# VectorE's spread stage and the next block's first one-hot moved ahead of the search of the next but one block's first tile

## The chip, the cores and the metric

The kernel runs on one core of a Trainium2 chip, in one launch. The metric is the device time in microseconds (us); it takes 1964.5 us, the median of three runs.

## What is computed

Input x has 8192 rows of 128 numbers. A feed-forward step is applied, then an attention-like mixing step over running sums, then the same feed-forward step with the same weights, each on normalised rows and each added to x. The feed-forward step is the one that the change touches:

```python
q = (hidden_states @ w_queries.T).reshape(b, t, 2, h, n)
sim = jnp.einsum('btphn,hkpn->pbthk', q, keys)          # 2 x 4 heads x 128 keys a row
sx, ix = jax.lax.top_k(sim[0], k)                       # k = 8
sy, iy = jax.lax.top_k(sim[1], k)
all_scores = (sx[..., :, None] + sy[..., None, :]).reshape(b, t, h, k * k)
all_idx = (ix[..., :, None] * nk + iy[..., None, :]).reshape(b, t, h, k * k)
scores, pos = jax.lax.top_k(all_scores, k)
indices = jnp.take_along_axis(all_idx, pos, axis=-1)
de = down_embed[indices]
ue = up_embed[indices]
ew = jnp.einsum('btd,bthkd->bthk', hidden_states, de)
ew = jax.nn.silu(ew) * jax.nn.softmax(scores, axis=-1)
experts_states = jnp.einsum('bthk,bthkd->btd', ew, ue)
mlp = jax.nn.silu(hidden_states @ w_gate.T) * (hidden_states @ w_up.T) @ w_down.T
return mlp + experts_states
```

Nothing is gathered. The kernel computes the products of every row with all 2048 experts, and multiplies them by a table of weights that is zero but for the 32 chosen ones; the expert index is written as a high part b and a low part a, and the table is a product of two one-hot matrices.

## The kernel before

**Blocks and tiles.** A tile is 128 rows, a block 4 tiles. Each of the two feed-forward phases has 16 blocks. Each engine runs its own program, in its order; engines wait for each other on semaphores only. A body with number n holds work of three blocks: the weights, gates and expert products of block n, the searches of block n+1 (tiles 1 to 3), and the first search of block n+2. Its flags are `cur` (n is a real block), `nxt` (n+1 is one) and `second` (n+2 is one). The first two blocks and the last two are written out, the others run in a loop of two bodies.

**VectorE, body n, in order:** `one_hot(n, 1)`; `residual(n-1)` (L1048) and `statistics(n+2)` (L918 to L923); `weigh(n, 0)`; `search(n+1, 1)`; `one_hot(n, 2)`; `weigh(n, 1)`; `search(n+1, 2)`; `one_hot(n, 3)`; `search(n+1, 3)`; `weigh(n, 2)`; `select(n+1)`; `weigh(n, 3)`; and at the end the three calls that the change reorders, `search(n+2, 0)`, `spread(n+1)` and `one_hot(n+1, 0)`.

- `search(m, t)` finds the eight largest similarities of every head of tile t (L931) and their places (L934), from the buffer `sim[:, t % 2]`. It waits for ScalarE's copies into it.
- `select(m)` builds candidate pairs and picks eight (L941 to L979). The values of L957 go to ScalarE for the exponential.
- `spread(m)` turns the choice into the one-hot low parts with weights (L989 to L1026). It waits for ScalarE's exponential, and when `vw` is written, SP issues 12 DMAs that lay it out as `vbd`: 4 for tile 0, then 8 for the other tiles.
- `one_hot(m, t)` writes the one-hot high parts `hot_b` (L1034), two buffers in turn.
- `weigh(n, t)` multiplies half of the activations `sg` by the gate products in PSUM (L1043). It waits for the first half of TensorE's gate products of the tile. POOL does the other half (L865) from `g_sb`, ScalarE's copy (L745) of the second half of the gate products.

**TensorE, body n:** `sims(n+1, 2)` (L572 to L574); `experts_down(n, 1)` (L584 to L586), in four quarters of 12 products, in this text "down 1"; `gates(n, 0)` (L609), 64 products from `vbd` and `hot_b`; `sims(n+1, 3)`; `gates(n, 1)`; `experts_up(n, 0)` (L623, which needs both weighings of the tile); `experts_down(n, 2)`; `experts_up(n, 1)`; `gates(n, 2)`; `experts_down(n, 3)`; `experts_up(n, 2)`; `gates(n, 3)`; `sims(n+2, 0)`; `experts_down(n+1, 0)`; the dense part (L593 to L595); `sims(n+2, 1)`; `experts_up(n, 3)`. Results of `sims`, `experts_down` and the dense part go through three PSUM banks in turn, and a product waits until ScalarE has taken out what was in its bank: the second quarter of "down 1" needs the bank of the first half of `sims(n+1, 2)`.

**ScalarE, body n:** copies the similarities of tile 2 of block n+1 (L733), applies the activation to "down 1" (L739), copies the second half of the gates of tile 0 (L745), copies the similarities of tile 3, and so on in TensorE's order. Ahead of a copy of similarities it waits until the search of the tile before in the same buffer is done:

```python
def take_sims(m, t):
    wait(act, top_d, 16 * (4 * m + t - 1))
```

**POOL, body n:** `weigh` of tile 0 (L865), a power of four numbers (L823), `weigh` of tile 1, two products for the normalisation (L829, L832), `weigh` of tile 2, L836 (low part of the turned rows), `weigh` of tile 3, then the dense product L891.

Of the kernel before, what the change touches and what calls it, by code (L numbers as in the profile page):

```python
# [44 lines left out]
def emit(nc, x, w_qkv_t, w_swiglu_t, w_out_t, w_queries, keys_t, down_t, up, w_gu_t, w_down_t, out):  # L45
# [5 lines left out]
    with ExitStack() as ctx:  # L51
# [149 lines left out]
        def wait(eng, s, value):  # L201

            if isinstance(value, int) and value <= 0:
                return
            eng.wait_ge(s, value)
# [3 lines left out]
        def wait_apart(dve, s, value):  # L209

            wait(dve, s, value)
            carried[0] += 1
            dve.memset(carrier[:, carried[0] % 16:carried[0] % 16 + 1], 0.0)

        def is_lead(n, base):

            return isinstance(n, int) and n == base - 2
# [72 lines left out]
        def is_final(n, base):  # L290

            return base == 0 and isinstance(n, int) and n == NB - 1

        def mixing_step(body, i):
            body(i, i % 2, lambda j: 0 <= i + j < NB)
# [607 lines left out]
        def _(dve):  # L903
# [5 lines left out]
            def statistics(n, base):  # L909

                if base == 0:
                    if isinstance(n, int) and n < 2:
                        dve.wait_ge(x_in0, 16)
                    else:
                        dve.wait_ge(x_in1, 16)
                wait(dve, xn_d, n)
                for t in range(TPB):
                    dve.bn_stats(stats[:, t, :], x_all[:, (n - base) * TPB + t, :]).then_inc(stat_d, 1)  # L918
                wait_apart(dve, stat_d, 9 * n + TPB)
                for t in range(TPB):  # L920
                    dve.bn_aggr(mv[:, t, :], stats[:, t, :]).then_inc(stat_d, 1)
                dve.wait_ge(stat_d, 9 * n + 8)
                dve.tensor_scalar(veps[:], mv[:, :, 1], LN_EPS, None, ALU.add).then_inc(stat_d, 1)  # L923

            def search(n, t):

                wait_apart(dve, sim_out, 8 * n + 2 * t + 2)
                views = [(top[:, s, t * H + h, :], idx_y[:, t * H + h, :] if s else idx_x[:, t * H + h, 1:1 + K],
                          sim[:, t % 2, (s * H + h) * NK:(s * H + h + 1) * NK]) for s in range(2) for h in range(H)]
                for best, _, keys in views:  # L930
                    dve.max(best, keys).then_inc(top_d, 1)  # L931
                wait_apart(dve, top_d, 64 * n + 16 * t + 2 * H)
                for best, where, keys in views:
                    dve.max_index(where, best, keys).then_inc(top_d, 1)  # L934
# [95 lines left out]
            def one_hot(n, t, odd):  # L1030

                wait(dve, g_mm, 8 * n + 2 * t - 2)
                pairs = b_t[:, odd, t * GR:(t + 1) * GR].rearrange("p (g e) -> p g e", e=2)
                dve.tensor_tensor(hot_b[:, t % 2], iota_b[:], pairs[:, :, None, :].broadcast_to([P, G2, P, 2]),  # L1034
                                  ALU.is_equal).then_inc(hot_d, 1)

            def weigh(n, t):

                dve.wait_ge(dn_out, 16 * n + 4 * t + 4)
                dve.wait_ge(g_mm, 8 * n + 2 * t + 1)  # L1040
                s = sg[:, t % 2].rearrange("p a (q g) -> p a q g", q=Q)[:, :, :, 0:GR // 2]
                g = gate[:, 0].rearrange("p c f -> p (c f)").rearrange("p (g q a) -> p a q g", q=Q, a=NA)
                dve.tensor_tensor(s, s, g, ALU.mult).then_inc(sg_d, 1)  # L1043

            def residual(n, base):
                dve.wait_ge(up_mm, 4 * n + 4)
                xv = x_all[:, block_of(n, base), :]
                dve.scalar_tensor_tensor(xv, acc[:], 0.5, xv, ALU.mult, ALU.add).then_inc(res_d, 1)  # L1048

            def body(base, n, cur, nxt, second, odd):  # L1050
                if isinstance(n, int) and n == -1:
                    dve.wait_ge(whi, 2)
                    dve.tensor_tensor(down[:, 1, :], down_stage, down[:, 0, :], ALU.subtract).then_inc(wsplit, 1)
                    dve.tensor_tensor(wgu[:, 1, :], gu_stage, wgu[:, 0, :], ALU.subtract).then_inc(wsplit, 1)
                for t in range(TPB):
                    if cur and t < TPB - 1:
                        one_hot(n, t + 1, odd)
                    if t == 0 and cur and not (isinstance(n, int) and n == base):
                        residual(n - 1, base)
                    if t == 0 and second and not is_lead(n, base):  # L1060
                        statistics(n + 2, base)
                    if isinstance(n, int) and n == -1 and t == TPB - 1:
                        dve.wait_ge(pconst, N_CONST)
                    if t == TPB - 1 and nxt:
                        select(n + 1)
                    if nxt and t == TPB - 2:
                        search(n + 1, t + 1)
                    if cur:
                        weigh(n, t)
                    if is_final(n, base) and t != TPB - 2:  # L1070
                        if t == 1:
                            dve.wait_ge(xt_d, NB)
                        mixing_step(mixing, {0: -3, 1: -2, TPB - 1: -1}[t])
                    if nxt and t < TPB - 2:
                        search(n + 1, t + 1)
                if second:
                    search(n + 2, 0)
                if nxt:
                    spread(n + 1, 1 - odd)
                    one_hot(n + 1, 0, 1 - odd)  # L1080
                if isinstance(n, int) and n == base + NB - 1:
                    residual(n, base)

# [2 lines left out]
            for s in range(2):  # L1086
                hi, lo = [keyw[:, i, :].rearrange("p (s h2 h1 k) -> p s h2 h1 k", s=2, h2=2, h1=2)[:, s] for i in range(2)]
                dve.tensor_tensor(lo, key_ps[s], hi, ALU.subtract).then_inc(key_split, 1)
            schedule(dve, 0, body)

            def after_last_sums():
# [3 lines left out]
            attention(dve, mixing, {NB - 1: after_last_sums})  # L1095
            dve.wait_ge(mix_d, NB)
            schedule(dve, 1, body)


# [31 lines left out]
```

## Time and profile before

| what | us |
|---|---|
| median of 3 runs (1964.27 to 1968.86) | 1964.5 |
| the profiled execution, and its span | 1971.87, 1970.1 |
| VectorE busy | 1834.9 |
| TensorE busy with products | 1644.1 |
| ScalarE busy | 903.5 |
| POOL busy | 749.9 |
| shortest operation at L977, L941, L948, L950, L1010, L923 | 0.691, 0.418, 0.418, 0.279, 0.180, 0.170 |

The shortest durations are from the view of one line. An engine's busy time counts an operation from start to end, also when it is held up in between, so the total of a line and its mean can lie far above the shortest. The mean granted clock of TensorE is 0.942 of its full speed.

### The profile page before, as it was taken

The numbers are of one execution on the slowest core, as the hardware profiler recorded it, in microseconds if no ns is written. First come the engines' busy times: TensorE is split into PE (matmuls) and PEld (weight loads), VectorE is DVE, ScalarE is ACT, GpSimd is POOL, SyncE is SP. The second block draws the span as 40 slices with busy tenths as digits, with TensorE's granted clock in tenths as the row PEclk, the third lists the DMA queues.
The fourth block names the chain that finished last, engine by engine and source line by source line (L and its number), as shares of the span: only waits on it lengthen the run. The fifth ranks groups of instructions, "written<-read, shape, count | busy, mean of one in ns | idle before, by whom it ended". The sixth has DMA issues, their size and how long they took to land.

```text
span 1970.1 us, 57321 instructions
## 1 busy us (share of the span) xinstructions
PE 1644.1 (83%) x21680; PEld 1467.3 (74%) x21680; DVE 1834.9 (93%) x6868; ACT 903.5 (46%) x1488; POOL 749.9 (38%) x432
## 2 busy tenths in 40 slices
PE   2888888898889888887888589898888888988887
PEld 0777777787778777887888478788777777777777
DVE  6999999999999999978887699999999999999993
ACT  2444444444444444425766344445344444444442
POOL 7333333333333333246665133333233333333332
PEclk7899999999999999998999789999999999999998
DMA  5000010100000000000000001111111111000111
GB/s 149 23 23 23 23 24 23 24 17 21 16 21 23 21 24 23 23 23 1 0 0 1 0 23 28 28 29 30 29 30 28 29 29 29 21 16 25 27 28 33
DMA packets 52552, 48.93 MB, mean 25 GB/s; under 512 B 6576, under 2 KB 49712, under 8 KB 52144
## 3 DMA queue, kind: packets, MB, share of 16 engines
q1 hardware_dynamic: 52272, 45.12, 9.1%
q8 instruction: 186, 3.05, 0.6%
q14 instruction: 94, 0.77, 0.1%
HBM read 7.34 MB, written 4.19 MB: 6 GB/s over the span
## 4 chain that ended last, share of the span: by engine, by line
DVE 66%; PE 14%; issue 10%; SPq 3%; ACT 2%; POOL 2%; DMA 1%; DVEq 1%; POOLq 0%; ACTq 0%
DVE hot_b L1034 10%; DVE top L931 7%; DVE idx_y L934 5%; DVE idx_x L934 5%; PE acc L623 4%; DVE pos L956 4%; DVE pick L977 4%; DVE sg L1043 4%; PE gate L609 3%; DVE pair L941 2%; DVE score L953 2%; SPq L535 2%; PE gate L342 2%; DVE pick L972 2%; DVE hot_a L1015 2%
## 5 line engine op out<-in xcount | busy, mean ns | idle before, releaser
L865 POOL TENSOR_TENSOR sg<-sg,g_sb 128x1024 f32<-128x1024 f32 x128 | 375.9, 2937 | 960.5 <-ACT g_sb L745 960.5
L623 PE MATMUL acc<-upw,sg 128*128 128x128 f32 x4096 | 489.5, 279 | 31.0 <-POOL sg L865 30.2
L623 PEld LDWEIGHTS acc<-upw,sg 128*128 128x128 f32 x4096 | 477.8, 195 | 36.5 <-issue 35.5
L609 PE MATMUL gate<-vbd,hot_b 128*128 128x64 f16 x8192 | 299.8, 201 | 145.9 <-DMA vbd<-vw 96.4
L609 PEld LDWEIGHTS gate<-vbd,hot_b 128*128 128x128 f16 x8192 | 290.6, 103 | 167.1 <-issue 85.3
L584 PE MATMUL stream<-xs,down 128*128 128x128 f16 x2048 | 353.7, 220 | 36.5 <-ACT sim L733 36.5
L739 ACT ACTIVATE sg<-stream 128x512 f32<-128x512 f32 x512 | 301.7, 599 | 137.9 <-PE stream L586 114.7
L586 PE MATMUL stream<-xs,down 128*128 128x128 f16 x2048 | 353.6, 220 | 0.0
L585 PE MATMUL stream<-xs,down 128*128 128x128 f16 x2048 | 353.6, 220 | 0.0
L733 ACT COPY sim<-stream 128x512 f32<-128x512 f32 x256 | 143.9, 589 | 356.2 <-DVE idx_y L934 208.8
L1034 DVE TENSOR_TENSOR hot_b<-iota_b,b_t 128x4096 f16<-128x4096 f16 x128 | 295.1, 2326 | 0.3 <-PE gate L609 0.3
L745 ACT COPY g_sb<-gate 128x1024 f32<-128x1024 f32 x128 | 129.7, 1013 | 333.6 <-PE gate L609 333.6
L584 PEld LDWEIGHTS stream<-xs,down 128*128 128x128 f16 x2048 | 201.4, 98 | 47.6 <-ACT sim L733 39.8
L931 DVE MAX8 top<-sim 128x8 f32<-128x128 f32 x1024 | 219.2, 335 | 17.1 <-issue 15.8
L585 PEld LDWEIGHTS stream<-xs,down 128*128 128x128 f16 x2048 | 201.4, 98 | 7.8 <-issue 0.6
L586 PEld LDWEIGHTS stream<-xs,down 128*128 128x128 f16 x2048 | 201.4, 98 | 0.0
L1043 DVE TENSOR_TENSOR sg<-sg,gate 128x1024 f32<-128x1024 f32 x128 | 155.6, 1215 | 33.6 <-PE gate L609 33.1
L934 DVE FIND_INDEX8 idx_y<-top,sim 128x8 uint16<-128x128 f32 x512 | 137.2, 291 | 0.0
L934 DVE FIND_INDEX8 idx_x<-top,sim 128x8 uint16<-128x128 f32 x512 | 136.8, 290 | 0.0
L572 PE MATMUL stream<-keyw,xs 128*128 128x512 f16 x256 | 102.8, 402 | 30.6 <-issue 17.6
L891 POOL TENSOR_TENSOR act_g<-act_g,act_u 128x1024 f32<-128x1024 f32 x32 | 77.1, 2409 | 117.5 <-ACT act_u L756 117.5
L573 PE MATMUL stream<-keyw,xs 128*128 128x512 f16 x256 | 102.6, 401 | 0.0
(144 smaller groups left out, 2788.0 us busy)
## 6 DMA issues: line engine op xcount, KB each, us to landing
vbd<-vw SPq DMA_DIRECT2D x256, 96.0 KB, 2.2
vbd<-vw SPq DMA_DIRECT2D x128, 64.0 KB, 2.1
out<-x_all SPq DMA_DIRECT2D x16, 256.0 KB, 2.3
sg<-down_t SPq DMA_DIRECT2D x1, 1024.0 KB, 7.8
x_all<-x SPq DMA_DIRECT2D x1, 512.0 KB, 4.3
sg<-w_gu_t SPq DMA_DIRECT2D x1, 256.0 KB, 5.7
w_qkv<-w_qkv_t SPq DMA_DIRECT2D x1, 192.0 KB, 3.2
sg<-w_queries SPq DMA_DIRECT2D x1, 128.0 KB, 4.0
```

The source lines that it names most:

```text
L584: pe.matmul(o, down[:, 0, e], xs[:, odd, 0, tok], start=True, stop=False)
L585: pe.matmul(o, down[:, 0, e], xs[:, odd, 1, tok], start=False, stop=False)
L586: mm = pe.matmul(o, down[:, 1, e], xs[:, odd, 0, tok], start=False, stop=True)
L609: mm = pe.matmul(o, keys, vbd[:, t, :, part, g // 2, :, g % 2], start=(part == 0), stop=(part == 1))
L623: mm = pe.matmul(acc[:, t, :], sg[:, t % 2, a, :], upw[:, a, :], start=False, stop=(a == NA - 1))
L733: act.copy(sim[:, t % 2, j * 512:(j + 1) * 512], stream[:, bank(f"sims {t}", j), :]).then_inc(sim_out, 1)
L739: act.activation(sg[:, t % 2, 4 * j:4 * j + 4, :].rearrange("p a t -> p (a t)"), stream[:, bank(f"down {t}", j), :], ACT.Silu).then_inc(dn ...
L865: pool.tensor_tensor(s, s, g, ALU.mult).then_inc(sg2_d, 1)
L931: dve.max(best, keys).then_inc(top_d, 1)
L934: dve.max_index(where, best, keys).then_inc(top_d, 1)
L1034: dve.tensor_tensor(hot_b[:, t % 2], iota_b[:], pairs[:, :, None, :].broadcast_to([P, G2, P, 2]), ALU.is_equal).then_inc(hot_d, 1)
L1043: dve.tensor_tensor(s, s, g, ALU.mult).then_inc(sg_d, 1)
```

## The change

The call of `search(n+2, 0)` moves behind `spread(n+1)` and `one_hot(n+1, 0)`, on VectorE alone. All waits and all counts of the semaphores stay as they are.

```diff
@@ -1073,11 +1073,11 @@
                     if nxt and t < TPB - 2:
                         search(n + 1, t + 1)
-                if second:
-                    search(n + 2, 0)
                 if nxt:
                     spread(n + 1, 1 - odd)
                     one_hot(n + 1, 0, 1 - odd)
+                if second:
+                    search(n + 2, 0)
                 if isinstance(n, int) and n == base + NB - 1:
                     residual(n, base)
```

VectorE's program between the last weighing of a block (L1043) and the first operation of the spread (L989), in the written-out block after the first:

```order
 L979 TENSOR_TENSOR pick<-pick 128x32x16
 L1043 TENSOR_TENSOR sg<-sg,gate 128x64x16
-L213 MEMSET carrier 128x1
-L931 MAX top<-sim 128x8 x8
-L213 MEMSET carrier 128x1
-L934 MAX_INDEX idx_x<-top,sim 128x8 x4
-L934 MAX_INDEX idx_y<-top,sim 128x8 x4
 L989 TENSOR_REDUCE wsum<-wexp 128x16
 L992 TENSOR_TENSOR picked<-pick 128x256
```

The search leaves this place, and the reduction of the spread stands directly behind the weighing.

VectorE's program at the end of the spread (L1026) in the same block, up to the residual (L1048) of the next body; the two operations at L1034 are the one-hots of tile 0 and tile 1 of block n+1:

```order
 L1021 TENSOR_TENSOR vw<-hot_a,w_hl 128x512 x2
 L1026 TENSOR_TENSOR vw<-hot_a,w_hl 128x1536 x2
-L1034 TENSOR_TENSOR hot_b<-iota_b,b_t 128x4096 x2
+L1034 TENSOR_TENSOR hot_b<-iota_b,b_t 128x4096
+L213 MEMSET carrier 128x1
+L931 MAX top<-sim 128x8 x8
+L213 MEMSET carrier 128x1
+L934 MAX_INDEX idx_x<-top,sim 128x8 x4
+L934 MAX_INDEX idx_y<-top,sim 128x8 x4
+L1034 TENSOR_TENSOR hot_b<-iota_b,b_t 128x4096
 L1048 SCALAR_TENSOR_TENSOR x_all<-acc,x_all 128x512
```

The search now stands between the one-hots of tile 0 and of tile 1. The orders of the other engines are the same in both kernels.

## Rows read from the trace of the kernel before

**Rows 1.** The page, part 1: busy us, share of the span, instructions.

```profile
PE 1644.1 (83%) x21680; PEld 1467.3 (74%) x21680; DVE 1834.9 (93%) x6868; ACT 903.5 (46%) x1488; POOL 749.9 (38%) x432
```

**Rows 2.** The view of waits: who waited for whom, us in total, times, longest.

```profile
ACT sim L733 <- DVE idx_y L934: 208.8, 33, 16.3
...
DVE sg L1043 <- PE gate L609: 33.1, 8, 10.4
...
DVE top L931 <- issue: 15.8, 9, 7.4
```

**Rows 3.** The timeline of VectorE, line 989: start us, us; first and sixteenth block.

```profile
59.99 0.27 DVE L989 TENSOR_REDUCE wsum<-wexp 128x16 f32<-128x128 f32 x1
...
836.70 0.28 DVE L989 TENSOR_REDUCE wsum<-wexp 128x16 f32<-128x128 f32 x1
```

**Rows 4.** The view of lines, VectorE: busy us, mean ns, then idle time before.

```profile
L977 DVE TENSOR_TENSOR pick<-pick 128x1024 f16<-128x1024 f16 x32 | 76.3, 2383 | 1.1
...
L941 DVE TENSOR_TENSOR pair<-top 128x256 f32<-128x256 f32 x32 | 48.9, 1529 | 0.1
...
L923 DVE TENSOR_SCALAR veps<-mv 128x4 f32<-128x4 f32 x32 | 47.2, 1476 | 1.1
...
L948 DVE TENSOR_TENSOR value<-idx_x 128x256 f16<-128x256 uint16 x32 | 28.8, 900 | 0.0
...
L1010 DVE CAST w_hl<-w_t 128x128 f16<-128x128 f32 x32 | 23.6, 736 | 0.0
L950 DVE CAST value<-idx_y 128x256 f16<-128x256 uint16 x32 | 22.6, 708 | 0.0
```

**Rows 5.** The timeline around 633, POOL and VectorE.

```profile
633.24 2.35 POOL L891 TENSOR_TENSOR act_g<-act_g,act_u 128x1024 f32<-128x1024 f32 x1 [3.25 <-ACT act_u L756]
...
633.30 2.38 DVE L1010 CAST w_hl<-w_t 128x128 f16<-128x128 f32 x1
```

**Rows 6.** The timeline from 427 to 444: VectorE, then POOL, then TensorE.

```profile
427.37 0.29 DVE L931 MAX8 top<-sim 128x8 f32<-128x128 f32 x1
...
431.15 0.28 DVE L989 TENSOR_REDUCE wsum<-wexp 128x16 f32<-128x128 f32 x1
...
436.79 4.49 DVE L1034 TENSOR_TENSOR hot_b<-iota_b,b_t 128x4096 f16<-128x4096 f16 x2
...
443.31 1.22 DVE L1043 TENSOR_TENSOR sg<-sg,gate 128x1024 f32<-128x1024 f32 x1
...
428.31 2.36 POOL L891 TENSOR_TENSOR act_g<-act_g,act_u 128x1024 f32<-128x1024 f32 x1 [3.01 <-ACT act_u L756]
...
439.18 2.87 PE L609 MATMUL gate<-vbd,hot_b 128*128 128x64 f16 x64 [2.28 <-DMA vbd<-vw]
```

**Rows 7.** The timeline of VectorE in the last block of phase 1.

```profile
1911.79 2.71 DVE L998 TENSOR_SCALAR ab<-picked 128x128 f16<-128x128 f16 x1
```

**Rows 8.** TensorE's timeline; two stretches (length; PE, PEld, DVE, ACT, POOL busy; PEclk; DMA share; GB/s).

```profile
445.46 2.06 PE L609 MATMUL gate<-vbd,hot_b 128*128 128x64 f16 x64 [1.33 <-DMA vbd<-vw]
...
1132.14 0.29 PE L584 MATMUL stream<-xs,down 128*128 128x128 f16 x1 [6.82 <-ACT sim L733]
...
1135.95 0.61 PE L593 MATMUL stream<-xs,wgu 128*128 128x512 f16 x1
...
1132.00:1134.00 2.00, 1.86 (x18) 1.86 (x19) 1.93 (x5) 1.44 (x4) 0.00 (x0) 0.50 0.03 8
1136.00:1138.00 2.00, 2.00 (x11) 0.90 (x10) 2.00 (x15) 1.48 (x3) 0.00 (x0) 0.90 0.00 0
```

**Rows 9.** The timeline: expert products of tile 0, third weighings of POOL.

```profile
447.88 3.74 PE L623 MATMUL acc<-upw,sg 128*128 128x128 f32 x32
...
461.40 2.89 POOL L865 TENSOR_TENSOR sg<-sg,g_sb 128x1024 f32<-128x1024 f32 x1 [5.82 <-ACT g_sb L745]
...
462.56 2.02 DVE L941 TENSOR_TENSOR pair<-top 128x256 f32<-128x256 f32 x1
...
616.70 3.42 POOL L865 TENSOR_TENSOR sg<-sg,g_sb 128x1024 f32<-128x1024 f32 x1 [7.52 <-ACT g_sb L745]
```

## The prediction

> **What bounds the kernel now.** Read first the busy shares: VectorE works 93% of the span, TensorE 83%, the others under half [rows 1]. Then VectorE's waits: on TensorE's gate products 33.1 us in all, on ScalarE's first copy of similarities 15.8 us (nine waits of about 1.05 us, shown as "issue" ahead of the top-8 operations) [rows 2]. So VectorE sets the time, and a reordering of its own work can only give back these waits, or the time in which its operations are held up. That second part is the larger one. Block spans are read as the distance between two reductions at line 989, one a block: from the first to the sixteenth of phase 0 it is 776.7 us, 51.8 us a block [rows 3]. Some 5 us of that are operations that last far longer than their shortest form.
>
> The view of lines tells which [rows 4]: the totals of 32 each, less 32 times the shortest (0.69 us at L977, 0.42 at L941 and L948, 0.28 at L950, 0.17 at L923, 0.19 at L1010, from the table above), are lost: L977 76.3 - 22.1 = 54 us, L941 35, L948 15, L950 13, L1010 17.5, and L923 42, of which 10 belong to one operation ahead of the first block and 32 to the blocks; in sum 166 us or 5.2 a block. A pair of rows shows why: POOL's product at L891 runs 633.24 to 635.59, VectorE's cast at L1010 begins at 633.30 and ends 0.1 us after it, 2.38 us instead of 0.19 [rows 5]. VectorE's searches (max, find-index), its weighings from PSUM and its transposes are not held so. The order of VectorE's work against POOL's therefore has a price, and the change alters it.
>
> The Trainium skill puts the pair of rows as a rule (SBUF — State Buffer, section "Who interferes with whom"): a VectorE operation that reads two tensors of SBUF, or runs in a two-port mode, and a GpSimd operation that reads SBUF exclude each other for a whole instruction. By that page the two-input products at L1002 and L1005 could be held as well, which would raise the second term below from 1.8 to 2.3 us a block and the sum by 15 us.
>
> **The change, part by part.** No operation is added or dropped. In 30 places (15 a phase) the search of 3.8 us that stood ahead of the spread (427.37 to 431.15) comes behind spread and first one-hot [rows 6]. The times below count from the end of the last weighing (427.37 in rows 6).
>
> Gain 1: the nine waits for ScalarE's copy end, as the spread needs nothing that is late (exponentials are done several us before). 10 us.
>
> Gain 2: L923. It is held where POOL's first weighing of a block, which needs all of the gate products of tile 0 and a 1.0 us copy, begins ahead of VectorE's first weighing. Below these products end later than today, so no block is held: 32 us.
>
> Loss 1: L891. POOL starts it 0.94 us after the last weighing (428.31), today beside the search that it doesn't disturb. The spread will now lie there. L1010 stands 1.47 us into the spread and POOL ends at 3.3: it ends at 3.4 instead of 1.65, 1.8 us a block, 54 us in 30; 17.5 of these are paid already: +36.5 us.
>
> Loss 2: L977. Today it is held by POOL's last weighing in two blocks of three (54 us); in the third POOL comes late and its weighing falls beside the search, free. With the spread there it is not free: the last block of phase 1, which has no search at that place, shows L998 held for 2.71 us by the weighing [rows 7]. So every block pays about 2.6 us in the one way or the other: 77 - 54 = +23 us.
>
> Loss 3: the first weighing of the next block. The wait that the change moves is ScalarE's. It may overwrite the similarities of tile 0 with those of tile 2 only when the search of tile 0 is done (33 such waits today, 209 us, all harmless to VectorE) [rows 2]. Behind this copy stand, in ScalarE's queue, the activations of tile 1 and the gate copy; and TensorE's products "down 1" need the PSUM banks it frees, with the gate products of tile 0 behind them in TensorE's queue. Today the search ends at 3.8. After: spread 5.64 + 1.8, one-hot 2.25, search 3.8, which ends at 13.4. VectorE then has the second one-hot, residual, statistics, 4.3 us (443.31 - 436.79 - 2.25), and asks for the gate products at 17.7. TensorE will have done the first quarter of "down 1" by about 7.5 (its products of the block before end at 5.5, two of the similarities follow) and stands from there until ScalarE has copied the first half of them, 0.7 us behind the search, at 14.1: 6.6 us. The nearest row is at 1132.14: after an idle stretch of 6.82 us, ended by the same copy, three quarters of "down" took 3.8 us (to 1135.95) at a granted clock of 0.50, that is 1.2 GHz, and it rose to 2.4 GHz only behind them, 0.90 on the mean of 1136 to 1138 [rows 8]. So the gate products start at 14.1 + 3.8 = 17.9 and their first half is done 1.0 to 2.0 us later (half of the 2.06 us at 445.46 [rows 8] at the full clock, twice that at 1.2 GHz): VectorE waits until 19.0 to 19.9, 1.3 to 2.2 us. The bounds are 0, if TensorE is granted 2.4 GHz at once (the three quarters then take half of 3.8 and the first half of the gates is there at 17.0), and 2.2, if the low clock lasts. The row of 1132.14 gives 1.3 to 1.6, as the clock there rose right behind the three quarters; I take 1.7, in 30 blocks +51 us. The earlier spread itself brings nothing: the spread ends 2.0 us earlier (3.8 - 1.8), so its first DMAs land at 9.8 and not at 11.8 (439.18 - 427.37 [rows 6]), 8 us before TensorE asks; and TensorE's waits on vbd, as at 439.18, end without shortening VectorE's path.
>
> The Trainium skill says the same of the clock (TensorE: Matmul & The Clock Gate, section "Loop structure matters more than you think"): an engine left idle at a wait falls back to the half rate. Without that rule the sum would be rival 2's.
>
> Loss 4: L941, L948, L950 behind the third weighing. Today POOL's third weighing begins 18.1 us after VectorE's first of the block (461.40 - 443.31), L941 at 19.25 (462.56); L941 is held 1.6 (2.02 - 0.42) and L948 behind it 0.96, by POOL's operation L836 that follows (1.38 against 0.42) [rows 6, 9]. POOL's first weighing will end 4.95 us after VectorE's (2.05 later: the other half of the gates and the copy, then 2.9), and TensorE's expert products, which need it, begin 0.4 us later than now (at 4.57, 447.88 [rows 9]); so POOL's third begins at 18.5, still ahead of L941. L941 is held 2.0 and L948 0.96, in every block: 3.0 x 30 = 90, less the 64 us of today (35 + 15 + 13 from rows 4) = +26 us. The third one-hot, due at 4.93, may be held up to 1.1 us by POOL's first weighing and its next operation; what it loses there L941 doesn't lose again.
>
> Nothing else counts. The DMA queue of SP gets the same issues earlier, POOL and ScalarE keep their orders, prologue and mixing stage are the same.
>
> Sum: -10 - 32 + 36.5 + 23 + 51 + 26 = +94.5 us. On the profiled execution's 1971.87 that is 2066; that execution is 0.4% above the median of the runs, 1964.5, on which it is **2059 us**, 4.8% slower.
>
> **Rivals.**
> 1. Faster: POOL's third weighing comes behind L941 instead of ahead of it. At 616.70 the weighing took 3.42 us instead of 2.9: POOL asked too late there, and it was POOL that waited [rows 9]. It takes a shift of POOL against VectorE of 0.75 us (19.25 - 18.5), say because the low clock outlasts the gate products. Then loss 4 turns into -64, and if the shift comes without a wait at the first weighing, loss 3 is 0: 94.5 - 90 - 51 = -46.5, 1918 us. Against it: TensorE would have to be late after the weighing and not before it. With the wait kept it is 1969, no change. Within this rival lies the plain hope that earlier values for TensorE end VectorE's waits: at most 16 + 33 us [rows 2], 1916.
> 2. Slower, but less: TensorE is granted 2.4 GHz after its pause, or pauses less, and the first weighing waits for nothing. 94.5 - 51 = +43.5, 2008 us. For it: the pause of 2.28 us at 439.18 [rows 6] left the products at 2.87 us instead of 2.06, so that a pause may cost little; against it the row of 6.82 us, a pause of the same length at the same place of a body (though at the start of phase 1).
> 3. Worse: all bounds against us: wait 2.2 (+15), the third one-hot held 1.1 beyond what L941 gives back (+33), L1005 held too (+15): 2122 us.
> 4. The order doesn't do what it says: excluded, nothing but VectorE's own program moves.
>
> **Numbers.** Forecast (2025 to 2092) 0.52; rival 2 and mixtures of it with some blocks of rival 1 (1971 to 2025) 0.22; rival 1 in full 0.14; no change (within 0.3%, 5.9 us, about what a measurement of this kernel can tell apart) 0.06; rival 3, 0.06. The range that holds 8 in 10 reaches over the forecast and rival 2: 1972 to 2092. Faster 0.14, same 0.06, slower 0.80.
>
> **What would show it.** In the profile after: L1010 (or L998) held in nearly all blocks, mean near 2 us instead of 0.74; L923 near 0.2; L977 or L998 with L977 together 2.6 a block; VectorE's wait on the gate products near 50 us more, TensorE pausing some 6 us inside "down 1" and its clock at 0.5 behind it; the waits of TensorE on vbd gone. Wrong would be: L923 still held (the gates came early), no wait at the first weighing (rival 2), or L941 at 0.42 us in most blocks (rival 1).

## The result and the profile after

The changed kernel takes 2048.9 us, the median of four runs (2046.96 to 2050.35), against 1964.6 for the kernel before in as many (1964.27 to 1968.86). The ratio is 1.0423, 95% interval 1.0405 to 1.0441: slower. The profiled execution took 2050.35 us.

The page of the changed kernel: its span, and its part 1, which answers to [rows 1].

```profile
span 2048.6 us, 57321 instructions
...
PE 1640.6 (80%) x21680; PEld 1467.6 (72%) x21680; DVE 1875.4 (92%) x6868; ACT 895.2 (44%) x1488; POOL 825.2 (40%) x432
```

VectorE has the same 6868 instructions and is busy for 40.5 us more (1834.9 before). POOL too has the same work and is busy for 75.3 us more: it is now held up as well, at the power of four numbers (L823, 32.3 us before and 70.5 after) and at the second product for the normalisation (L832, 33.3 and 71.1). The span grew by 78.5 us (from 1970.1). The other half of it is VectorE's idle time, which the view of waits shows, to be read beside [rows 2].

```profile
ACT sim L733 <- DVE idx_y L934: 456.4, 63, 15.1
...
PE stream L584 <- ACT sim L733: 239.7, 60, 7.8
...
DVE sg L1043 <- PE gate L609: 59.7, 24, 10.6
...
DVE hot_b L1034 <- issue: 17.6, 10, 1.9
...
DVE top L931 <- issue: 7.4, 1, 7.4
```

ScalarE's waits for the search have doubled in number (33 to 63). That does not matter to ScalarE, but TensorE stands behind its copies 60 times, where it did 18 times before. By the timeline 30 of these are short ones ahead of the dense part (in nearly all blocks 1.8 us, 58 us in all); the other 30 are at "down 1", once a block, and make 181 us. And VectorE's waits at the weighings rose from 8 to 24. A new line has come up: VectorE idle ahead of a one-hot, ten times, with no releaser. The short waits ahead of the search are gone; the one of 7.4 us that is left lies ahead of the loops.

The view of lines, which answers to [rows 4] (busy us, mean ns, idle before):

```profile
L977 DVE TENSOR_TENSOR pick<-pick 128x1024 f16<-128x1024 f16 x32 | 99.5, 3110 | 1.1
L941 DVE TENSOR_TENSOR pair<-top 128x256 f32<-128x256 f32 x32 | 75.7, 2365 | 0.1
...
L1010 DVE CAST w_hl<-w_t 128x128 f16<-128x128 f32 x32 | 55.6, 1738 | 0.0
L948 DVE TENSOR_TENSOR value<-idx_x 128x256 f16<-128x256 uint16 x32 | 40.2, 1256 | 0.0
...
L923 DVE TENSOR_SCALAR veps<-mv 128x4 f32<-128x4 f32 x32 | 14.4, 450 | 1.1
...
L950 DVE CAST value<-idx_y 128x256 f16<-128x256 uint16 x32 | 9.0, 280 | 0.0
```

L977, L941, L948 and L1010 rose; L923 and L950 fell. The timeline of the reductions at L989, first and sixteenth block, beside [rows 3]:

```profile
56.07 0.28 DVE L989 TENSOR_REDUCE wsum<-wexp 128x16 f32<-128x128 f32 x1
...
876.17 0.28 DVE L989 TENSOR_REDUCE wsum<-wexp 128x16 f32<-128x128 f32 x1
```

820.1 us over 15 blocks is 54.7 a block, against 51.8. The blocks are also alike now, about 54.6 us each in the steady part, where they lay between 47 and 56 before.

One block of the changed kernel in the timeline, from the end of the last weighing at 658.68 to POOL's third weighing of the next block; VectorE, then POOL, ScalarE and TensorE:

```profile
658.68 0.28 DVE L989 TENSOR_REDUCE wsum<-wexp 128x16 f32<-128x128 f32 x1
...
659.61 0.22 DVE L1005 TENSOR_TENSOR ab<-bclamp,picked 128x128 f16<-128x128 f16 x1
...
660.16 1.97 DVE L1010 CAST w_hl<-w_t 128x128 f16<-128x128 f32 x1
...
672.10 2.27 DVE L1034 TENSOR_TENSOR hot_b<-iota_b,b_t 128x4096 f16<-128x4096 f16 x1
...
676.20 0.17 DVE L923 TENSOR_SCALAR veps<-mv 128x4 f32<-128x4 f32 x1
677.48 1.22 DVE L1043 TENSOR_TENSOR sg<-sg,gate 128x1024 f32<-128x1024 f32 x1 [1.11 <-PE gate L609]
...
682.41 2.27 DVE L1034 TENSOR_TENSOR hot_b<-iota_b,b_t 128x4096 f16<-128x4096 f16 x1
...
696.62 2.73 DVE L941 TENSOR_TENSOR pair<-top 128x256 f32<-128x256 f32 x1
...
659.65 2.40 POOL L891 TENSOR_TENSOR act_g<-act_g,act_u 128x1024 f32<-128x1024 f32 x1 [3.02 <-ACT act_u L756]
...
682.40 3.15 POOL L823 TENSOR_TENSOR rstd<-veps,mhalf 128x4 f32<-128x4 f32 x1
...
696.19 2.88 POOL L865 TENSOR_TENSOR sg<-sg,g_sb 128x1024 f32<-128x1024 f32 x1 [3.50 <-ACT g_sb L745]
...
672.29 1.07 ACT L733 COPY sim<-stream 128x512 f32<-128x512 f32 x2 [11.42 <-DVE idx_y L934]
...
672.93 0.29 PE L584 MATMUL stream<-xs,down 128*128 128x128 f16 x1 [6.70 <-ACT sim L733]
...
676.32 2.07 PE L609 MATMUL gate<-vbd,hot_b 128*128 128x64 f16 x64
```

This is one of the 20 blocks in which VectorE waits at the first weighing. L1010 ends as L891 does. The search ends where the second one-hot begins (672.10), ScalarE copies, and TensorE goes on after a pause of 6.70 us. Its three quarters of "down 1" take 3.39 us (672.93 to 676.32), and VectorE, which asks for the gate products at 676.37, 17.7 us behind the last weighing, waits for 1.11. L941 is held behind POOL's third weighing.

TensorE's clock in the same block (columns as in [rows 8]):

```profile
668.00:672.00 4.00, 0.00 (x0) 0.00 (x0) 3.96 (x27) 0.00 (x0) 0.00 (x0) 0.63 0.61 147
673.00:675.00 2.00, 2.00 (x20) 2.00 (x21) 2.00 (x3) 1.44 (x3) 0.00 (x0) 0.50 0.14 33
677.00:679.00 2.00, 2.00 (x51) 1.62 (x48) 1.52 (x4) 0.70 (x2) 0.00 (x0) 1.00 0.04 8
```

It falls to 1.2 GHz in the pause, is still there when the products start again, and is back at 2.4 GHz by 677.

### The profile page after: what moved, and what is told of

Its sections match the earlier page's. It is cut to its first block, busy times and chain, and to the rows that moved or that the text cites. A ratio compares the mean times of both kernels' runs of the same rounds, so it can differ in the third digit from the quotient of the medians.

```text
span 2048.6 us, 57321 instructions
## 1 busy us (share of the span) xinstructions
PE 1640.6 (80%) x21680; PEld 1467.6 (72%) x21680; DVE 1875.4 (92%) x6868; ACT 895.2 (44%) x1488; POOL 825.2 (40%) x432
## 4 chain that ended last, share of the span: by engine, by line
DVE 71%; PE 11%; issue 11%; ACT 3%; POOL 1%; DVEq 1%; SPq 1%; DMA 0%; POOLq 0%; ACTq 0%
DVE hot_b L1034 10%; DVE top L931 9%; DVE idx_y L934 6%; DVE idx_x L934 6%; DVE pick L977 5%; DVE pos L956 4%; DVE pair L941 4%; DVE sg L1043 3%; DVE w_hl L1010 3%; DVE score L953 2%; PE gate L342 2%; DVE vw L1026 2%; DVE pick L972 2%; DVE value L948 2%; DVE hot_a L1015 2%
## 5 line engine op out<-in xcount | busy, mean ns | idle before, releaser
L584 PE MATMUL stream<-xs,down 128*128 128x128 f16 x2048 | 397.8, 233 | 241.4 <-ACT sim L733 239.7
L623 PEld LDWEIGHTS acc<-upw,sg 128*128 128x128 f32 x4096 | 470.3, 193 | 51.8 <-issue 49.9
L584 PEld LDWEIGHTS stream<-xs,down 128*128 128x128 f16 x2048 | 216.5, 106 | 259.6 <-ACT sim L733 250.2
L585 PE MATMUL stream<-xs,down 128*128 128x128 f16 x2048 | 397.0, 233 | 0.0
L586 PE MATMUL stream<-xs,down 128*128 128x128 f16 x2048 | 395.7, 233 | 0.0
L1034 DVE TENSOR_TENSOR hot_b<-iota_b,b_t 128x4096 f16<-128x4096 f16 x128 | 294.5, 2302 | 18.0 <-issue 17.6
L609 PEld LDWEIGHTS gate<-vbd,hot_b 128*128 128x128 f16 x8192 | 261.7, 98 | 24.6 <-DMA vbd<-vw 15.0
L609 PE MATMUL gate<-vbd,hot_b 128*128 128x64 f16 x8192 | 267.1, 193 | 14.6 <-DMA vbd<-vw 14.5
L585 PEld LDWEIGHTS stream<-xs,down 128*128 128x128 f16 x2048 | 216.6, 106 | 7.8 <-issue 0.6
L586 PEld LDWEIGHTS stream<-xs,down 128*128 128x128 f16 x2048 | 216.8, 106 | 0.0
L1043 DVE TENSOR_TENSOR sg<-sg,gate 128x1024 f32<-128x1024 f32 x128 | 155.2, 1213 | 60.0 <-PE gate L609 59.7
L891 POOL TENSOR_TENSOR act_g<-act_g,act_u 128x1024 f32<-128x1024 f32 x32 | 79.0, 2469 | 115.9 <-ACT act_u L756 115.9
L572 PE MATMUL stream<-keyw,xs 128*128 128x512 f16 x256 | 99.2, 388 | 29.3 <-issue 16.6
L977 DVE TENSOR_TENSOR pick<-pick 128x1024 f16<-128x1024 f16 x32 | 99.5, 3110 | 1.1
```

Of the source, the lines that this page charges most:

```text
L584: pe.matmul(o, down[:, 0, e], xs[:, odd, 0, tok], start=True, stop=False)
L585: pe.matmul(o, down[:, 0, e], xs[:, odd, 1, tok], start=False, stop=False)
L586: mm = pe.matmul(o, down[:, 1, e], xs[:, odd, 0, tok], start=False, stop=True)
L609: mm = pe.matmul(o, keys, vbd[:, t, :, part, g // 2, :, g % 2], start=(part == 0), stop=(part == 1))
L623: mm = pe.matmul(acc[:, t, :], sg[:, t % 2, a, :], upw[:, a, :], start=False, stop=(a == NA - 1))
L977: dve.tensor_tensor(rows[:, :, 0:32], rows[:, :, 0:32], rows[:, :, 32:64], ALU.add).then_inc(tail_d, 1)
```

## The experiments

The table sums up what follows. "Held" is the busy time of the line in the profile less 32 times its shortest operation; "three" is L941, L948 and L950 together; one-hots are the busy time of all 128; the waits are VectorE's at the weighings, and ahead of a one-hot without a releaser. Line numbers are those of the kernel before. All numbers are us.

| kernel | span | L1010 held | L977 held | three held | L923 held | one-hots | weighing waits | one-hot idle |
|---|---|---|---|---|---|---|---|---|
| before | 1970.1 | 17.8 | 54.2 | 64.6 | 41.8 | 295.1 | 33.1 | 0 |
| after | 2048.6 | 49.8 | 77.4 | 89.2 | 9.0 | 294.5 | 59.7 | 17.6 |
| e1 search between | 2019.3 | 49.9 | 77.3 | 85.3 | 26.6 | 293.2 | 32.0 | 0 |
| e2 L891 late | 2006.3 | 0.1 | 77.4 | 88.2 | 14.1 | 297.9 | 66.6 | 18.2 |
| e3 third buffer | 2025.6 | 21.3 | 36.1 | 45.3 | 23.3 | 326.0 | 30.2 | 7.2 |
| e4 before, L891 late | 2033.1 | 0.1 | 74.8 | 92.1 | 32.2 | 364.6 | 25.1 | 0 |
| e6 TensorE busy | 2014.7 | 49.8 | 77.3 | 76.5 | 9.0 | 294.0 | 37.4 | 17.4 |
| e7 split choice | 1978.3 | 0.1 | 4.7 | 70.6 | 41.2 | 292.5 | 44.3 | 0 |
| e8 split, L891 late | 1901.0 | 0.2 | 4.7 | 49.1 | 17.5 | 303.2 | 31.4 | 0 |
| e9 L891 late, TensorE busy | 1963.6 | 0.1 | 77.4 | 83.4 | 10.2 | 301.8 | 27.9 | 17.8 |

Each ratio below is to the kernel before, timed beside it on the same chip. The changed kernel, run again in this way (e5), gave 2048.8 us, 1.0411 (1.0354 to 1.0468).

> The changed kernel once more, on the chip of the experiments, as their base: 2045 to 2058.

**e1: the spread alone ahead of the search.** This keeps the spread's part of the change and undoes the one-hot's.

```diff
                     spread(n + 1, 1 - odd)
-                    one_hot(n + 1, 0, 1 - odd)
                 if second:
                     search(n + 2, 0)
+                if nxt:
+                    one_hot(n + 1, 0, 1 - odd)
```

> The changed kernel with the search of the next but one block between spread and first one-hot: spread, search, one-hot of tile 0. The spread stays directly behind the last weighing, the search ends 2.25 us earlier than in the changed kernel. Account 1 (VectorE held by POOL at L1010 and in every block at L977, and TensorE started late behind ScalarE's copy): the wait at the first weighing goes (TensorE resumes 2.25 us earlier, the first half of the gate products is there about 1 us before it is asked for), the hold at L1010 stays at 1.8 us in nearly every block, L977 at 3.3, the hold at L941 shrinks somewhat; about 52.3 us a block instead of 54.6, 1985 us (1973 to 2000). Account 2 (the late search is everything, the holds by POOL are the same wherever the spread stands): back to 1965. Account 3 (only the holds count, TensorE's late start is harmless): 2045 to 2050.

Measured: 2015.8 us, 1.0207 (1.0152 to 1.0263). The waits:

```profile
DVE sg L1043 <- PE gate L609: 32.0, 7, 10.6
```

So the waits at the first weighing are from the one-hot ahead of the search: with the search 2.3 us earlier they are back at before's 33.1. L1010 and L977 are held just as in after, so these two terms belong to the spread. The idle time ahead of the second one-hot is gone too. The expected 1985 was missed by 31 us, of which 17.6 are one term: L923 is held again, for 2.52 us in 7 of the blocks, which makes 26.6 us with the one ahead of the first block, 9.0 in after. (The hold of L941, L948 and L950, which was to shrink, shrank by 4 us.) Earlier gates bring POOL's first weighing ahead of VectorE's again in those blocks (one of them: POOL at 607.93, L923 at 608.12, VectorE's weighing at 610.72), and that is how Gain 2 was described: it comes from the gates being late, and goes with them.

**e2: L891 kept out of the spread.** POOL waits for the spread before it starts L891.

```diff
                     pool.wait_ge(mlp_out, 4 * (n + 1) + 4)
+                    pool.wait_ge(v_d, n + 2)
```

> The changed kernel, and POOL waits ahead of L891 until VectorE's last product of the spread is written, so that L891 falls beside the one-hot and the search. Account 1: L1010 back to 0.19 us, everything behind it 1.8 us earlier, the wait at the first weighing stays at about 1.1 us since search and TensorE move together; 52.8 us a block, 1999 us (1990 to 2008). Account 2 (holds don't matter): 2049. A rival within account 1, that the low clock ends later against the gates as the pause is shorter: 1999 to 2020.

Measured: 2003.8 us, 1.0153 (1.0113 to 1.0192), 45 below after. The view of lines (L1010 stands one line lower here):

```profile
L1011 DVE CAST w_hl<-w_t 128x128 f16<-128x128 f32 x32 | 5.9, 185 | 0.0
```

The cast is at its shortest in all blocks, and 49.7 us went from it; 6.9 came back as waits at the weighings and 5.1 at L923. This shows Loss 1: L1010 is held by L891 and by nothing else.

**e3: a third buffer for the similarities.** With `sim[:, [0, 1, 2, 1][t]]` ScalarE's copy of tile 2 needs the search of tile 2 of the block before, and not the one that was moved.

```diff
-                wait(act, top_d, 16 * (4 * m + t - 1))
+                wait(act, top_d, 16 * (4 * m + t - (1 if t % 2 else 3)))
```

> The changed kernel with a third buffer for the similarities, so that ScalarE's copy of tile 2 doesn't wait for the search of tile 0. TensorE's pause inside the products of tile 1 goes, and the wait at the first weighing with it (1.1 us in most blocks). Account 2 (the late search is everything): 1965. Account 1: what is won is given back as a hold, since the gate products of tile 0 then end at 12 us behind the last weighing, POOL's first weighing runs from 13.2 to 16.1, and the second one-hot, due at 13.4, is held for up to 2.6 us; TensorE then pauses ahead of the gate products of tile 1 instead. Behind that POOL's third weighing may come behind L941. 52.8 to 55.8 us a block, 2040 us (2000 to 2075).

Measured: 2020.8 us, 1.0232 (1.0189 to 1.0275). The waits at the weighings are at 30.2, as they should be if ScalarE's late copy causes them. But the time fell by 28 us and not by what the waits and the holds of L1010, L977 and L941 gave free, since other operations are held in their place. The timeline of e3, VectorE and POOL:

```profile
665.32 2.85 POOL L865 TENSOR_TENSOR sg<-sg,g_sb 128x1024 f32<-128x1024 f32 x1 [9.62 <-ACT g_sb L745]
...
665.76 4.56 DVE L1034 TENSOR_TENSOR hot_b<-iota_b,b_t 128x4096 f16<-128x4096 f16 x1
...
702.61 2.97 POOL L865 TENSOR_TENSOR sg<-sg,g_sb 128x1024 f32<-128x1024 f32 x1 [5.90 <-ACT g_sb L745]
...
702.91 2.72 DVE L998 TENSOR_SCALAR ab<-picked 128x128 f16<-128x128 f16 x1
...
708.83 3.99 DVE L1026 TENSOR_TENSOR vw<-hot_a,w_hl 128x1536 f16<-128x1536 f16 x2
```

In the one kind of block POOL's first weighing (665.32) falls on the second one-hot, and L977 and L1010 are still held; in the other its last weighing (702.61) falls on L998, and L891, which follows, on L1026, a pair that takes 1.82 us in the blocks where nothing holds it. The one-hots take 31.5 us more than in after, L998 41.2 and L1026 34.6; besides, VectorE now waits 11.9 us ahead of one-hots for gate products. In the later blocks of a phase the two kinds alternate, 50.0 and 59.1 us.

**e4: the same wait on POOL, in the kernel before.**

> The kernel before, with the same wait of POOL ahead of L891. Account 1: the holds at L1010 (nine blocks of 2.2 us) go; L891 runs at about 13.9 us behind the last weighing, beside residual and statistics, and POOL's first weighing comes behind VectorE's, so that most holds at L923 go too (32 us), while the blocks in which L941 and L977 are free become fewer. 1955 us (1940 to 1970). Account 2: 1965.

Measured: 2034.9 us, 1.0278 (1.0203 to 1.0352). This is the largest miss among the experiments: 1955 was expected, and it is 65 us slower than before, timed beside it (the spans differ by 63). L1010 is free as expected (0.1), but the one-hots take 69.5 us more. The timeline:

```profile
448.24 6.67 DVE L1035 TENSOR_TENSOR hot_b<-iota_b,b_t 128x4096 f16<-128x4096 f16 x2
...
448.47 4.29 POOL L892 TENSOR_TENSOR act_g<-act_g,act_u 128x1024 f32<-128x1024 f32 x1 [11.71 <-DVE vw L1027]
```

In the kernel before, the two one-hots in a row took 4.49 us [rows 6]. Here POOL asks 0.23 us into the first one, waits until that ends, and takes the next turn ahead of the second, which then waits 2.2 us: POOL's 4.29 us are by this estimate some 2.0 of waiting and 2.3 of work. Two operations of VectorE in a row do not keep POOL out. The Trainium skill (SBUF — State Buffer, section "Who interferes with whom") says that issue order decides who blocks, and that whoever issues first has the pair for one whole instruction; this row agrees, as POOL had issued before the second one-hot did. The blocks that had escaped the holds at L977 and L941 are gone with it (74.8 and 92.1 held, 54.2 and 64.6 before), and all blocks last 54.6 us.

**e6: TensorE kept busy in its pause.** It computes the first quarter of "down 1" nine times and keeps the last result, so that it works until ScalarE's copy.

```diff
-                    for a in range(4 * j, 4 * j + 4):
+                    for a in list(range(4 * j, 4 * j + 4)) * (9 if t == 1 and j == 0 else 1):
```

> The changed kernel, in which TensorE computes the first quarter of its products of tile 1 nine times instead of once (same bank, same values, 5.4 us more at full clock), so that it is busy in most of the pause of 6.7 us ahead of the second quarter. The late start stays, the low clock behind it should go. Account 1 as predicted (late start and low clock together make the wait): the three quarters take 2.1 us instead of 3.4, the first half of the gate products is there 1.3 us earlier, and the wait at the first weighing (1.1 us in two blocks of three) goes; POOL's later weighings move with it. 20 to 30 us faster than the changed kernel, 2025. Rival (the late start alone makes the wait): no change, 2049. Rival (what is won at the first weighing is lost to POOL at L923 or L941): 2045 to 2060.

Measured: 2016.7 us, 1.0249 (1.0192 to 1.0306), 32 below after, with more work for TensorE. Its timeline:

```profile
660.70 0.23 PE L584 MATMUL stream<-xs,down 128*128 128x128 f16 x1 [1.35 <-ACT sim L733]
...
662.72 1.47 PE L609 MATMUL gate<-vbd,hot_b 128*128 128x64 f16 x44
```

And a stretch of e6 (columns as in [rows 8]):

```profile
660.00:662.00 2.00, 1.30 (x24) 1.31 (x25) 2.00 (x1) 1.95 (x4) 0.00 (x0) 1.00 0.55 131
```

The three quarters take 2.0 us (660.70 to 662.72) at 2.4 GHz and not 3.4, and the waits at the weighings fall from 59.7 to 37.4; L941 is held 13 us less. The wait at the first weighing is therefore for the most part the low clock behind the pause; the late start that is left costs about 4 us (37.4 against before's 33.1). The idle time ahead of the second one-hot stays (17.4), so it is another thing. The Trainium skill (TensorE: Matmul & The Clock Gate, section "Loop structure matters more than you think") says that products which follow a long wait of TensorE run cold, and the prediction drew on it for this fall. Both rows agree: a granted clock of 0.50 behind 6.70 us, 1.00 where the pause is filled.

**e7: the choice split by the search.** In the kernel before, `search(n+2, 0)` goes into `select(n+1)`, ahead of L977, to take that line and the spread out from beside POOL's last weighing.

```diff
                 dve.wait_ge(tail_d, at(n, "worth"))
+                between()
                 rows = pick[:].rearrange("p s m i k -> p (s m) (i k)")
...
-                        select(n + 1)
+                        select(n + 1, lambda: search(n + 2, 0) if second else None)
...
-                if second:
+                if second and not nxt:
                     search(n + 2, 0)
```

> The kernel before, with the search of the next but one block moved the other way, forward: into the select stage, ahead of L977, where POOL's last weighing runs. A search isn't held, so that weighing costs nothing there. Account 3 of the holds (they are a matter of what lies beside POOL's operations): L977 back to 0.69 us in every block, the search waits 0.7 us for ScalarE's copy, L941 held as before, the spread meets L891 with its first operations, 1.3 us. 51.4 us a block, 1947 us (1925 to 1975). Rival (the time follows the search's distance to ScalarE's copy only): the same as before, 1965 to 1970.

Measured: 1972.9 us, 1.0034 (1.0007 to 1.0061): at the upper end of the range, no gain. The view of lines of e7 (L977 and L992 stand one line lower):

```profile
L993 DVE TENSOR_TENSOR picked<-pick 128x256 f16<-128x256 f16 x32 | 44.0, 1376 | 0.0
...
L978 DVE TENSOR_TENSOR pick<-pick 128x1024 f16<-128x1024 f16 x32 | 26.8, 837 | 0.1
```

L1010 is free, and L977 in all blocks but the last of each phase, which gives back 67 us (49.5 and 17.7). But L992, the spread's second operation, is held 31 us more (44.0 against 12.9 before), by L891; the search, now early, waits 33 us more for ScalarE's copies and behind L972; and the weighing waits are 11 up.

**e8: e7, with L891 late as in e2, and residual and statistics ahead of the second one-hot,** so that no one-hot follows a one-hot where POOL asks.

```diff
-                    if cur and t < TPB - 1:
+                    if cur and 0 < t < TPB - 1:
                         one_hot(n, t + 1, odd)
...
                         statistics(n + 2, base)
+                    if cur and t == 0:
+                        one_hot(n, 1, odd)
```

> The run with the search inside the select stage, and two more edits: POOL waits ahead of L891 until the spread is written, and VectorE does residual and statistics ahead of the one-hot of tile 1, so that L891 falls beside them. Account 1 and 3: no hold at L977 and L1010, at most 0.5 us at the end of the statistics, L941 held 2 to 3 us; about 50 us a block, 1910 us (1890 to 1945). Rival (as in the kernel before with that wait: L891 takes the port between two one-hots and costs 2.2 us a block again): 1960 to 1990.

Measured: **1900.3 us, 0.9645 (0.9587 to 0.9704)**. This beats both kernels. The view of lines of e8 (all lines one or two lower):

```profile
L942 DVE TENSOR_TENSOR pair<-top 128x256 f32<-128x256 f32 x32 | 33.0, 1031 | 0.1
...
L979 DVE TENSOR_TENSOR pick<-pick 128x1024 f16<-128x1024 f16 x32 | 26.8, 837 | 0.1
...
L1012 DVE CAST w_hl<-w_t 128x128 f16<-128x128 f32 x32 | 6.0, 186 | 0.0
```

L977, L992 and L1010 are all free, L923 is held 24 us less than in before and the three lines 15 less; the one-hots cost 8 more, not 69 as in e4. The wait on POOL that cost 65 us in one order of VectorE's work is part of the best kernel in another. What the wait and the new order give each, no run separates. What is left are the 49.1 us held at L941, L948 and L950, and idle time ahead of the search, 41.0 us in 11 waits, of which 7.4 lie ahead of the loops.

**e9: e2 and e6 together** (the first quarter seven times), to see whether the two causes add up.

> The changed kernel with both remedies: POOL waits ahead of L891 until the spread is written, and TensorE computes the first quarter of its products of tile 1 seven times. If the hold at L1010 and the wait at the first weighing are separate terms, as in account 1, they add: 46 us of work, 3.3 at L941 and L948 and 2.6 at L977, 51.9 us a block, 1975 us (1960 to 1990), about the kernel before, whose blocks have the same mean for other reasons. Rival (they are one effect seen twice, the one remedy taking what the other took): 1998 to 2005, as with the wait ahead of L891 alone.

Measured: 1963.5 us, 0.9975 (0.9947 to 1.0003). Its views of waits and lines, the latter for L1010:

```profile
DVE sg L1044 <- PE gate L609: 27.9, 12, 8.7
```

```profile
L1011 DVE CAST w_hl<-w_t 128x128 f16<-128x128 f32 x32 | 5.9, 185 | 0.0
```

The two take 85 us off the changed kernel; alone they take 45 and 32, in sum 77. They are separate causes, and without them the changed order is as fast as the one before, with L977's and L941's holds still in every block.

## Why the prediction was right, and where its terms were off

The forecast was 2059 us, +94.5. Measured were 2048.9, +84.3 between the medians and +78.5 between the two profiled executions; the terms below are read from these two, of which the one before was 0.4% above its median and the one after 0.1%. The likeliest case came in. Term by term:

- **Gain 1** (-10): the search's waits fell by 8.4 us, 15.8 to 7.4. Right in kind. The prediction read the row as nine waits of 1.05 us; it is eight of them, and one of 7.4 us ahead of the loops, which stays.
- **Gain 2** (-32): L923 fell by 32.8 us, and 9.0 us of what is left lie in one operation ahead of the first block. Right; e1 shows its condition, since the holds come back once the gates are early.
- **Loss 1** (+36.5): L1010 rose by 32.0. Right in kind, a little too high. The hold is as worked out (1.96 us where it takes 0.18 unheld), but it is in 28 blocks and not in 30: that of the first block of each phase stays free. And 17.8 us, not 17.5, were paid already, as the shortest form is 0.18 us and not 0.19. e2 shows the cause.
- **Loss 2** (+23): 54.2 to 77.4, +23.2. Right: L977 is held in 30 blocks, in 21 before, each time by a weighing of POOL that began 0.15 to 0.22 us ahead of it. In the block shown above:

```profile
653.71 2.92 POOL L865 TENSOR_TENSOR sg<-sg,g_sb 128x1024 f32<-128x1024 f32 x1 [7.61 <-ACT g_sb L745]
...
653.92 3.25 DVE L977 TENSOR_TENSOR pick<-pick 128x1024 f16<-128x1024 f16 x1
```

  L998, which could have paid in its place, doesn't (4.7 us in all).
- **Loss 3** (+51) is the term that was mis-sized. The waits at the weighings rose by 26.6 us, in 16 more places. Its chain was right: the gate products were asked for 17.7 us behind the last weighing, as worked out, and TensorE's pause was 6.70 us for 6.6. But three quarters of "down 1" took 3.4 us for 3.8, as the clock came back a little earlier than in the row at 1132.14. (That row isn't from the same place of a body, as the prediction has it: the dense part follows it, so its products are those of tile 0, and not "down 1".) The wait of the block shown is 1.11 us where 1.7 was taken (and 1.3 was the lower of the two readings of that row). And it is not in all 30 blocks. In ten others, where the place of the loop's jump back lies between the search and the second one-hot, VectorE is idle for 1.5 to 1.9 us ahead of that one-hot, as here at 728.49. It then asks for the gate products later, and doesn't wait for them.

```profile
728.49 2.29 DVE L1034 TENSOR_TENSOR hot_b<-iota_b,b_t 128x4096 f16<-128x4096 f16 x1 [1.75 <-issue]
...
720.58 0.39 PE L572 MATMUL stream<-keyw,xs 128*128 128x512 f16 x1 [1.79 <-issue]
```

  (The second row is TensorE's, at the start of the same body; it is taken up below.) The prediction did not have VectorE's idle times: 17.6 us. Together the two make +44.2, but that this is near 51 is in part luck, as 17.6 of it have another cause than the one that the term was worked out from.
- **Loss 4** (+26): 64.6 to 89.2, +24.6. Right: POOL's third weighing began 18.7 us behind VectorE's first (677.48 to 696.19, worked out: 18.5) and L941 came behind it. The third one-hot, which was to be held up to 1.1 us, isn't held at all: at 682.41 VectorE has the turn and POOL's power of four numbers waits, 3.15 us long. That, and the same at L832 behind the fourth one-hot, is POOL's 75 us.

These terms give -8 - 33 + 32 + 23 + 44 + 25 = +83, and L1021, whose holds went (28.4 to 24.3 us in all), takes 4 off: +79 for 78.5 measured. (L1026, 2.1 up, and L998, 2.9 down, nearly cancel.)

Rival 1 needed POOL's third weighing to slip behind L941, by 0.75 us. It moved by 0.2 us against what was worked out and held L941 in all blocks but the first of each phase. Rival 2 needed the clock or the pause to cost nothing: in e6, where TensorE pauses for 1.35 us only and keeps its clock, 2016.7 us was left, near the 2008 it gave, so its price was right and its condition didn't come in. Rival 3's extra hold of L1005 was not seen (7.0 us for 32, the shortest form). L1005 starts at 659.61 and L891 at 659.65, so VectorE was first by 0.04 us; by the Trainium skill (SBUF — State Buffer, section "Who interferes with whom") the turn then was VectorE's, and what would have happened with L891 0.1 us earlier no run here shows.

**What stays open.** That the ten idle times are from the loop's jump back is argued and not shown. Their number fits (five in each of two phases) and their place; TensorE has an idle time of the same kind at the start of its own body in the same ten bodies (1.6 to 1.8 us, the second row above), and in the kernel before too (1.6 to 2.1 us); and VectorE has none in e1, where a one-hot stands at that place. But no run isolated it. Why some blocks of the kernel before escaped their holds was not taken apart further than by e4. A version with e8's order and a third buffer against the search's 41 us was not tried.

## What to carry to other kernels

Where two engines take turns at a resource, read the shortest duration of every operation beside its mean, and price a reordering by what it puts beside what: not one operation was added here, and 4.2% were lost. A search or another operation that nothing holds is a good neighbour for the other engine's work; moving it away opens the place to operations that are held. Moving a wait on the other engine can free one operation and cost more at the next one: it must be tried together with the order of both engines, as e4 and e8 show.

## What the runs showed of the hardware

- Between two one-hots of VectorE that stand in a row, POOL's waiting operation gets the turn: 6.67 us for the pair in place of 4.49 (e4).
- A pause of 6.70 us on TensorE is followed by products at 1.2 GHz (672.93 until after 675), and by 677 the clock is back at 2.4 GHz; with a pause of 1.35 us in its place the granted clock stayed at 2.4 GHz (e6).
- The loop's jump back seems to cost VectorE 1.5 to 1.9 us where short operations stand ahead of it, and nothing that the profile shows where a one-hot of 2.3 us does; TensorE has 1.6 to 2.1 us at that point in both kernels. That it is the jump is not shown.
- A cheap operation of POOL on four numbers took 3.15 us beside a one-hot of 2.27 us, and 1.01 us where none ran (e3).
